# Query and key features ordered (feature of the head, head), stacks loaded in three transfers per half

## What was changed

The features of q and k are ordered (feature of the head, head) instead of (head, feature): the weights wq and wk are copied on ScalarE into that order at the start of each projection (wqe, wke), and the scratch in DRAM has the shape [B, 2, 3, HD, H, N]. The parts of k are stored in reverse order, so that the six rows of a stack are three runs of neighbouring parts in both tensors: 3, 2 and 1 parts. Half a stack of q or k is then loaded by three transfers of 48, 32 and 16 rows of 8 KB, before by six of 16 x 8 rows of 1 KB. The biases of q and k are written once, element by element, into a scratch of columns in DRAM, and are loaded from it in the new order by four loads of 128 single numbers in each of the two later projections. In the first projection the norms of all heads take 64 partitions instead of 128, and q_scale and k_scale are loaded as two columns of 16 numbers and applied with the factor.

```diff
-Q_REPS = [(0, 0), (1, 0), (2, 0), (3, 1), (4, 1), (5, 2)]
-K_REPS = [(0, 0), (1, 1), (2, 2), (3, 0), (4, 1), (5, 0)]
+REPS = [(0, 3), (3, 2), (5, 1)]
+def part_at(s, part):
+    return part if s == 0 else 2 - part
...
 def phase_start
+            for name, src in columns.items():
+                sp.dma_start(k.columns[name].rearrange("s (g p) -> (s g) p", p=P), src.rearrange("p j -> j p"), allow_slow_non_contiguous=True
+                             ).then_inc(k.columns_kept, 16)
...
 def phase_project
-                    sp.dma_start(small[:, :], w["factors"]).then_inc(s_w, 16)
+                    sp.wait_ge(s_same, 1)
+                    for s in range(2):
+                        sp.dma_start(small[32 * s:32 * s + H, 0:1], w["factors"].rearrange("(h e) (s g) -> s e g h", e=HD, s=2)[s, 0],
+                                     allow_slow_non_contiguous=True).then_inc(s_w, 16)
                 else:
-                    sp.dma_start(small[:, :], w["bqk"]).then_inc(s_w, 16)
+                    sp.wait_ge(k.columns_kept, 16 * len(k.columns))
+                    for j, (s, m) in enumerate(QK4):
+                        src = k.columns[tag][s].rearrange("(h e) -> e h", e=HD)[m * (HD // 2):(m + 1) * (HD // 2), :]
+                        sp.dma_start(small[:, j:j + 1], src, allow_slow_non_contiguous=True).then_inc(s_w, 16)
                     sp.dma_start(bv[:, :], over_partitions(w["bv"])).then_inc(s_w, 16)
...
-                        sp.dma_start(k.split[ds(b, 1), s, :, m * P:(m + 1) * P, :].rearrange("b c p t -> p (b c) t"),
+                        sp.dma_start(k.split[ds(b, 1), s, :, m * (HD // 2):(m + 1) * (HD // 2), :, :].rearrange("b c e h t -> (e h) (b c) t"),
                                      parts[par][:, s, m, :, :]).then_inc(s_st[par], 16)
...
-                    src, ww = (xnT, wq) if s == 0 else (xnT if own else cxT, wk)
+                    src, ww = (xnT, wqe) if s == 0 else (xnT if own else cxT, wke)
...
-                nc.tensor.matmul(ps[6 + j % 2][:, :], spreadT[:, j, :], factor[:, :], start=True, stop=True).then_inc(s_bc[par], 1)
+                nc.tensor.matmul(ps[6 + j % 2][:, :], spreadT[0:NORMS, QK4[j][0], :], factor[:, :], start=True, stop=True).then_inc(s_bc[par], 1)
...
                 act.wait_ge(s_w, w_all)
+                for dst, src in ((wqe, wq), (wke, wk)):
+                    for c in range(KC):
+                        nc.scalar.activation(dst[:, c, :].rearrange("p (e h) -> p e h", h=H), src[:, c, :].rearrange("p (h e) -> p e h", e=HD),
+                                             ACT.Copy).then_inc(s_we, 1)
...
-                nc.vector.tensor_tensor(factor[:, :], ratio[:, :], root[:, :], ALU.mult).then_inc(s_fac[par], 1)
+                nc.vector.scalar_tensor_tensor(out=factor[:, :], in0=ratio[:, :], scalar=small[0:NORMS, 0:1], in1=root[:, :], op0=ALU.mult, op1=ALU.mult).then_inc(s_fac[par], 1)
...
 def phase_core
-        def stack_loads(eng, b, par, half, reps, s, dst):
-            for r, part in reps:
-                src = k.split[ds(b, 1), s, part, half * P:(half + 1) * P, :].rearrange("b (h e) t -> e (b h) t", e=HD)
-                eng.dma_start(dst[par][r * HD:(r + 1) * HD, half * 8:half * 8 + 8, :], src).then_inc(s_ld[half][par], 16)
+        def load_q(eng, b, par, half):
+            for r, n in REPS:
+                src = k.split[ds(b, 1), 0, 0:n, :, half * 8:half * 8 + 8, :].rearrange("b c e h t -> (b c e) (h t)")
+                eng.dma_start(qs[par][r * HD:(r + n) * HD, half * 8:half * 8 + 8, :].rearrange("e h t -> e (h t)"), src).then_inc(s_ld[half][par], 16)
+        def load_k(eng, b, par, half):
+            for r, n in REPS:
+                src = k.split[ds(b, 1), 1, 3 - n:3, :, half * 8:half * 8 + 8, :].rearrange("b c e h t -> (b c e) (h t)")
+                eng.dma_start(ks[par][r * HD:(r + n) * HD, half * 8:half * 8 + 8, :].rearrange("e h t -> e (h t)"), src).then_inc(s_ld[half][par], 16)
...
-        k.split = scratch("qk_split", [B, 2, 3, D, N], BF16)
+        k.split = scratch("qk_split", [B, 2, 3, HD, H, N], BF16)
```

More of the change, by code:

```diff
@@ L38 @@
 ALLX = (0, 1)
-SEM_BASE, SEM_BANK = 99, 72
+SEM_BASE, SEM_BANK = 99, 68
 class Phase:
@@ L144, in before, with phase_start @@
     return (pair[0], it * each + each) if par else (pair[1], it * each)
-def phase_start(k, x_dram):
+def phase_start(k, x_dram, columns):
     nc = k.nc
@@ L155, in phase_start @@
     made = ph.sem("const_made")
+    k.columns = {name: nc.dram_tensor(f"columns_{name}", [2, D], F32, kind="Internal").ap() for name in columns}
+    k.columns_kept = k.ctx.enter_context(nc.semaphore("columns_kept", num=k.next_own_sem()))
     k.x_first, k.x_rest = (k.ctx.enter_context(nc.semaphore(name, num=k.next_own_sem())) for name in ("x_first", "x_rest"))
@@ L213 @@
 EPS_NORM = 1e-6
+NORMS = 64
 QK4 = [(0, 0), (0, 1), (1, 0), (1, 1)]
@@ L236, in phase_project @@
         ps = ph.banks()
-        wq, wk, wv = (ph.sb(x, [P, KC, D]) for x in ("wq", "wk", "wv"))
+        wq, wk, wv, wqe, wke = (ph.sb(x, [P, KC, D]) for x in ("wq", "wk", "wv", "wqe", "wke"))
+        s_we = ph.sem("weights_by_feature")
         small = ph.sb("small", [P, 4])
@@ L246, in phase_project @@
             square = [ph.sb(f"square{j}", [P, N]) for j in range(4)]
-            root, ratio, factor = (ph.sb(x, [P, N]) for x in ("root", "ratio", "factor"))
+            root, ratio, factor = (ph.sb(x, [NORMS, N]) for x in ("root", "ratio", "factor"))
             head_of = ph.sb("head_of", [P, 32])
-            spread = ph.sb("spread", [P, 4, P])
-            spreadT = ph.sb("spreadT", [P, 4, P])
+            spread = ph.sb("spread", [P, 2, P])
+            spreadT = ph.sb("spreadT", [P, 2, P])
             s_sq, s_n2, s_rt = ph.pair("square"), ph.pair("norm2"), ph.pair("root")
@@ L264, in phase_project @@
         s_st = ph.pair("stored")
-        w_all = 16 * (4 if own else 5)
+        w_all = 16 * (5 if own else 8)
         with nc.Block() as block:
@@ L293, in _ @@
                 if own:
[L295 to L301, removed]
+                    nc.gpsimd.memset(small[:, :], 0.0).then_inc(s_same, 1)
+                    nc.gpsimd.memset(head_of[:, :], 0.0).then_inc(s_same, 1)
                 for p in ALLX:
@@ L310, in low @@
                         pool.wait_ge(s_mid[par], it * 4 + j + 1)
-                        nc.gpsimd.tensor_tensor(parts[par][:, s, m, 2, :], rest[j][:, :], parts[par][:, s, m, 1, :],
+                        nc.gpsimd.tensor_tensor(parts[par][:, s, m, part_at(s, 2), :], rest[j][:, :], parts[par][:, s, m, part_at(s, 1), :],
                                                 ALU.subtract).then_inc(s_lo[par], 1)
@@ L373, in _ @@
                 if own:
-                    pe.wait_ge(s_spread, 5)
-                    for j in range(4):
-                        last = nc.tensor.transpose(ps[7][:, j * P:(j + 1) * P], spread[:, j, :], k.ident[:, :])
+                    pe.wait_ge(s_spread, 3)
+                    for s in range(2):
+                        last = nc.tensor.transpose(ps[7][:, s * P:(s + 1) * P], spread[:, s, :], k.ident[:, :])
                     last.then_inc(s_spread, 1)
@@ L381, in _ @@
                     if own:
-                        pe.wait_ge(s_spread, 7)
+                        pe.wait_ge(s_spread, 5)
+                    if first:
+                        pe.wait_ge(s_we, 2 * KC)
                     pe.wait_ge(s_xnT[par], it * KC + KC)
@@ L422, in _ @@
                         pe.wait_ge(s_sq[par], it * 4 + 4)
-                        for j in range(4):
-                            last = nc.tensor.matmul(ps[0][32 * j:32 * j + 32, :], head_of[:, :], square[j][:, :], start=True, stop=True)
+                        for j, (s, m) in enumerate(QK4):
+                            last = nc.tensor.matmul(ps[0][32 * s:32 * s + 32, :], head_of[:, :], square[j][:, :], start=(m == 0), stop=(m == 1))
                         last.then_inc(s_n2[par], 1)
@@ L456, in high @@
                     s, m = QK4[j]
-                    nc.scalar.activation(parts[par][:, s, m, 0, :], qk[par][j][:, :], ACT.Copy).then_inc(s_hi[par], 1)
+                    nc.scalar.activation(parts[par][:, s, m, part_at(s, 0), :], qk[par][j][:, :], ACT.Copy).then_inc(s_hi[par], 1)
                 def middle(j, it, par):
@@ L461, in middle @@
                     s, m = QK4[j]
-                    nc.scalar.activation(parts[par][:, s, m, 1, :], rest[j][:, :], ACT.Copy).then_inc(s_mid[par], 1)
+                    nc.scalar.activation(parts[par][:, s, m, part_at(s, 1), :], rest[j][:, :], ACT.Copy).then_inc(s_mid[par], 1)
                 def split(it, par, outs):
@@ L481, in _ @@
                 act.wait_ge(s_w, w_all)
+                for dst, src in ((wqe, wq), (wke, wk)):
+                    for c in range(KC):
+                        nc.scalar.activation(dst[:, c, :].rearrange("p (e h) -> p e h", h=H), src[:, c, :].rearrange("p (h e) -> p e h", e=HD),
```

(31 more changed lines are left out.)

## The computation

```python
# layer 0, self-attention: Wq, Wk, Wv without bias
q = silu(x @ Wq.T); k = silu(x @ Wk.T); v = silu(x @ Wv.T)      # split into 16 heads of 16
scores = einsum(q / (|q| + eps), k / (|k| + eps)) * (|q| * q_scale) * (|k| * k_scale)
out = softmax(where(tril, scores, -inf)) @ v ; out = out @ Wo.T
# layers 0 and 1, cross-attention on ctx: biases, scores / sqrt(16); a mask in layer 0
q = x @ Wq + bq; k = ctx @ Wk + bk; v = ctx @ Wv + bv
out = softmax(q k^T / 4) @ v @ Wo + bo
```

## The kernel as it stood

| | us |
|---|---|
| median of 3 runs | 2857.45 |
| the profiled execution's own time | 2856.29 |
| its span in the profile | 2854.5 |
| TensorE busy (PE) | 2372.0 (83%) |
| VectorE busy (DVE) | 1596.0 (56%) |
| ScalarE busy (ACT) | 1288.2 (45%) |
| GpSimd busy (POOL) | 641.1 (22%) |

### One profiled run, no edit

One profiled execution on the slowest core, in us unless ns is written; L12 is line 12 of the kernel. 1 busy time (PEld: TensorE's weight loads), 2 busy tenths in 40 slices (PEclk: granted clock), 3 DMA queues, 4 the chain that ended last, 5 costly groups with the idle time before them and its releaser, 6 DMA issues. The chain is left out here.

```text
span 2854.5 us, 43894 instructions
## 1 busy us (share of the span) xinstructions
PE 2372.0 (83%) x12790; PEld 1253.3 (44%) x12839; DVE 1596.0 (56%) x4403; ACT 1288.2 (45%) x1996; POOL 641.1 (22%) x509
## 2 busy tenths in 40 slices
PE   6948989979389999997719998589969589999965
PEld 3413444456223333333619997356646222222233
DVE  6756767535377776771600000446635478878657
ACT  4714556626326665564103332123316347767721
POOL 4530101003421111211340000454433300000022
PEclk9968999989669999998859999699989779999977
DMA  3475766256945544521655554200005865555122
GB/s 132 159 151 80 120 107 95 54 171 207 203 70 84 89 75 75 80 41 49 212 168 191 177 179 145 66 23 0 0 28 194 203 84 86 101 84 87 34 69 66
DMA packets 254898, 302.46 MB, mean 106 GB/s; under 512 B 19600, under 2 KB 217744, under 8 KB 254608
## 3 DMA queue, kind: packets, MB, share of 16 engines
q1 hardware_dynamic: 211488, 223.33, 36.4%
q10 hardware_dynamic: 40176, 68.82, 8.3%
q0 software_dynamic: 3072, 8.39, 0.9%
HBM read 200.86 MB, written 98.44 MB: 105 GB/s over the span
## 5 line engine op out<-in xcount | busy, mean ns | idle before, releaser
L909 ACT ACTIVATE core_probs<-core_t 128x1024 f32<-128x1024 f32 (+3 forms) x768 | 680.6, 912 | 429.7 <-PE core_t L832 187.0
L785 PE MATMUL core_s<-core_ks,core_qs 96*128 96x512 bf16 (+3 forms) x1536 | 531.5, 383 | 180.3 <-DMA core_ks<-qk_split 87.1
L829 PE MATMUL core_t<-core_qs,core_ks 99*128 99x512 bf16 (+3 forms) x1536 | 479.8, 359 | 12.9 <-ACT core_probs L909 7.4
L986 DVE CUSTOM_DVE_ANT_0 core_scratch<-core_s,core_add_q 128x512 f32<-128x512 f32 x512 | 342.6, 690 | 168.3 <-PE core_s L785 134.5
L785 PEld LDWEIGHTS core_s<-core_ks,core_qs 96*128 96x128 bf16 x1536 | 128.3, 98 | 671.4 <-DVE core_rowmax L989 223.2
L989 DVE TENSOR_REDUCE core_rowmax<-core_s 128x1 f32<-128x512 f32 x512 | 334.7, 688 | 84.3 <-PE core_s L785 80.2
L816 PE MATMUL core_o<-core_probs,core_vs 128*32 128x512 f32 (+3 forms) x3072 | 371.5, 556 | 0.7 <-ACT core_probs L909 0.7
L986 DVE CUSTOM_DVE_ANT_0 core_scratch<-core_s,core_ahead_q 128x128 f32<-128x128 f32 (+3 forms) x512 | 235.0, 489 | 115.1 <-PE core_s L785 105.2
L747 POOL TENSOR_TENSOR core_negrest<-core_negmax,core_negpart 8x512 f32<-8x512 f32 x48 | 55.2, 1150 | 1047.8 <-ACT core_negpart L926 1047.8
L829 PEld LDWEIGHTS core_t<-core_qs,core_ks 99*128 99x128 bf16 x1536 | 150.0, 99 | 145.1 <-ACT core_probs L909 40.5
L1568 DVE TENSOR_TENSOR moe_y<-moe_bank,moe_b 128x256 f32<-128x256 f32 x39 | 16.6, 425 | 323.7 <-PE moe_bank L1509 323.7
(11 more groups left out here) (230 smaller groups left out, 3342.2 us busy)
## 6 DMA issues: line engine op xcount, KB each, us to landing
moe_w1t<-in_moe_w ACTq DMA_DIRECT2D x39, 1024.0 KB, 4.9
qk_split<-proj_parts SPq DMA_DIRECT2D x96, 384.0 KB, 2.7
core_qs<-qk_split SPq DMA_DIRECT2D x288, 128.0 KB, 4.7
core_ks<-qk_split SPq DMA_DIRECT2D x252, 128.0 KB, 7.6
v_heads<-proj_v SPq DMA_DIRECT2D x24, 1024.0 KB, 5.0
core_vs<-v_heads SPq DMA_DIRECT2D x24, 1024.0 KB, 10.9
attn_out<-core_attn SPq DMA_DIRECT2D x24, 512.0 KB, 3.4
proj_cx<-in_ctx ACTq DMA_DIRECT2D x16, 512.0 KB, 4.5
```

The lines of the kernel that those rows point to most:

```text
L785: nc.tensor.matmul(s_bank[u % 2][:, 0:n], qs[par][0:SROWS, h, i * P:(i + 1) * P], ks[par][0:SROWS, h, 0:n], start=True, stop=True).then_in ...
L829: last = nc.tensor.matmul(out, ks[par][0:MROWS, h, kt * P:(kt + 1) * P], qs[par][0:MROWS, h, c0:N], start=True, stop=not masked)
L909: nc.scalar.activation(probs[s % 2][:, 2 * pair:2 * pair + 2, c0:N], t_bank[pair][:, :, c0:N], ACT.Exp, scale=scale).then_inc(s_exp[pair], 1)
L986: nc.vector.tensor_tensor_reduce(out=scratch[u % 2][:, 0:n], in0=s_bank[u % 2][:, 0:n], in1=add, scale=1.0, scalar=-3.0e38, op0=ALU.add, o ...
```

## Timing with the edit

The kernel needs nearly the same time, 0.5% more.

The changed kernel takes 2871.62 us, the median of 5 runs (2869.14 to 2875.1), against 2857.45 before (5 runs beside it, 2856.36 to 2857.91): a ratio of 1.005, 95% interval 1.0036 to 1.0065. That is 14 us slower, where 8 us faster was forecast, and outside the range.

The account below looks back on a forecast made before the run. The prediction took TensorE's wait for the first stacks at three core heads as what faster loads could shorten: 12 to 18 us saved, 7 us of added costs, so 5 to 11 us less: 2849 us, range 2836 to 2862.

Parts of the forecast that it names:

- the price of these numbers: Head of the first projection: 1,024 four-byte packets ahead of the first weights, at most 79 ns each over 16 engines, cost 5 us.
- the stacks' loads gain 4 to 6 us per core head: Head of each attention core: rows of 8 KB and half the issues save 4 to 6 us, 12 to 18 in all.
- Pays at three heads and nowhere else: Attention cores: stacks are fetched ahead in mid-core, so faster loads help only where TensorE waits, three times, 87.1 us in all.
- the norms on 64 partitions instead of 128 gain nothing: Projections: factors on 64 partitions keep the same free size, so no gain was counted.
- the later projections with their single numbers: Heads of the other two projections: 512 four-byte packets for 128 before, ahead of the bias, cost 2 us each at most.
- the copies of the weights hide: Projections: the four weight copies on ScalarE fall mostly into its wait for the first transposes; within 7 us for all costs.
- The way to the other side: Projection and core heads: four-byte rows cost two or three 1 KB packets, issue and latency hold first stacks; 2866 us, slower 0.20.

## Afterwards

### Why the prediction was wrong

The kernel became 14 us slower because 1,024 numbers of 4 bytes, two transfers that write the biases as columns into DRAM, are issued ahead of the first weights. TensorE's first instruction moved from 18.21 to 37.26 us. With those two transfers moved behind the weights the kernel took 2853.02 us, and added alone to the kernel before they made it 2878.47 us (the kernel before beside both: 2858.33).

The step that failed first is the price of these numbers, "5 us" at most: I spread 1,024 packets over 16 engines and took the 79 ns of a 1 KB packet for an upper bound. They cost 19 to 21 us. With the 128 features instead of the four columns as the outer dimension they cost 6.1 us, so the form of the transfer, four long columns, made two thirds of it. The remaining third is near the 5 us I gave: what the sum had wrong is the spread over 16 engines. The packet counts fit 4 engines for the four columns and 16 for the other form, and 79 ns on 4 engines would be 20 us, an estimate that meets the measured time. It is not shown that the time arises so: a four-byte packet itself takes 9 ns in the trace (median), and why so much time passes between them, and why the weights behind them arrive only by 36.9 us (before 17.6), stays open.

That the stacks' loads gain 4 to 6 us per core head, 12 to 18 in all, also failed: the wait from issue to first score fell from 15.75, 16.16 and 16.40 to 13.19, 13.28 and 12.98 us, 8.9 us in sum. I took the mean rates of whole queues (215 GB/s) for the rate of this stretch, which was 134, and put it down to the length of rows. Rows of 8 KB on 16 neighbouring partitions brought nothing (16.1 to 16.4 us). What limits is that a transfer lands on few neighbouring partitions: with the rows six partitions apart the kernel before, its 1 KB rows kept, needed 9.9 to 11.2 us and took 2823.18 us in all. So the change most likely gained because its transfer of three parts covers 48 partitions; why rows two apart do as well as rows six apart (10.0 to 10.2 us) is open.

"Pays at three heads and nowhere else" failed too, to the good. In the second core the maxima wait for a mask that is issued behind the first batch's 24 stack transfers; faster stacks brought it earlier, and the first maximum came 16.0 us behind the first score instead of 20.0. That stage became 7.9 us shorter; 2.5 us more fell between the 33rd and the 65th score, where the granted clock rose from half to full (0.5 to 1.0) 59.8 us behind the first score instead of 69.9. Loading the mask ahead of the stacks took the changed kernel, with the columns moved behind the weights and the rows six partitions apart, from 2832.19 to 2818.91 us. The wait was in the trace of before, as VectorE's maxima, not as a transfer.

That the norms on 64 partitions instead of 128 gain nothing was put in the sum as no change, and missed what they cost. The sums of squares of two tiles now add into the same 32 rows and take 1.92 instead of 1.06 us, and a batch of the first projection takes 17.75 instead of 17.13 us, 3.7 us over six batches. With the sums written apart again (the addition of the two halves left out), in the kernel with its weights and biases reordered before the launch, 2851.38 us came out against 2854.71. About 0.26 us per batch remains without a shown cause.

Nearly right were the later projections with their single numbers, 1.2 us more wait in both together where I allowed 2 each. That the copies of the weights hide agrees with the times: without them, and without the columns, the kernel took 2854.71 us (0.9994 of before beside it), no less than the 2853.02 (0.9982) with the copies. The first products of the first projection ran at half rate in the changed kernel (1.06 us each instead of 0.59), so that its first batch took 15.69 us instead of 12.39; but with the projection left as it was and only the stack rows spread it took 15.36, so that is not the change's.

The way to the other side that I named, four-byte rows at two or three times the price of a 1 KB packet and stacks held by issue and latency, gave 2866 us, without a sum behind it, and on the side where the kernel landed; that was luck, for neither half happened so: in the form with 128 features outside, the numbers cost near what I gave, and the stacks went faster with as many transfers as before once their rows were spread.

### What to carry to other kernels

Count a transfer of single elements by its outer dimension, and look at what stands behind it in the queue: a rearrangement that is needed much later must not be issued ahead of the first weights. When a load is slower than the same bytes elsewhere in the trace, look at which partitions it writes before changing its rows: a step between partitions was one line and gave 17 us at the three heads and 34 us in all, where the new layout gave 9 us at the heads. And follow each head to the last thing that it waits for, also where the engine named is another one: here a mask behind the stacks was worth 13 us.

### What the runs showed of the hardware

- At the head of the first core, transfers of 16 rows to neighbouring partitions ran at 134 GB/s with rows of 1 KB and 125 with rows of 8 KB; two or six partitions apart at 215 to 231 GB/s.
- 1,024 four-byte numbers from DRAM to DRAM, issued first, put off TensorE's start by 19 to 21 us with an outer dimension of 4, and by 6 us with one of 128. SyncE's issue of the two transfers took 13.0 and 9.4 us (7.4 and 7.9 of it for the first, where a weight in that place took 7.7), and 4.7 us behind the other loads. The four-byte packets themselves took 9 ns each in the median.
- Four matmuls of 32 columns, each with its own 32 output rows, took 1.06 us together; four that add by pairs into two groups of rows took 1.91 to 1.92 us, one behind the other or in turn.
- The factor with three operands on VectorE took 0.74 us in some batches and 1.24 to 1.35 us in others of the same kernel, but 0.74 to 0.77 us in all batches behind the first once the sums of squares were written apart; as a plain product it took 0.68 us in the median.
